# Cross-attention and routed FFN block: first and last batch with orders of their own, spare PSUM banks, smaller weight pieces, identity transposes

## The chip, the core and the metric

The kernel runs on one core of a Trainium2 chip. The metric is the device time of one execution in microseconds (us). The engines are TensorE (PE; matrix products and transposes; its loading of weights is PEld), VectorE (DVE), ScalarE (ACT), GpSimd (POOL) and SyncE (SP), which issues the DMAs. Each runs its own instruction list in order, and they meet at semaphores.

## What is computed

For each of 16 batches of x (256 x 256) with a context of the same shape: causal attention with 16 heads of 64 (queries from the layer-normed x, keys and values from the context), added with a gate; then a routed block in which only the 128 highest-scoring of the 256 rows go through a second attention (16 heads of 16) and a gated FFN (width 682) and are added back.

```python
x = x + jnp.tanh(g_xattn[0]) * _L0_xattn_ref(ctx_1024, _layernorm(x, axis=-1), ctx_1024, ...)   # keys, queries, values
x = x + jnp.tanh(g_ffn[0]) * _L0_ffn_ref(_layernorm(x, axis=-1), ...)
...
_, idx = jax.lax.top_k(scores, CAP)                    # CAP = 128 of 256 rows
h = rmsnorm(x_sel, g1); qkv = (h @ W_qkv.T)            # 16 heads of 16, causal softmax -> o
x_attn = o @ W_out.T
h2 = rmsnorm(x_sel + x_attn, g2)
x_ff = jax.nn.silu(h2 @ W1.T) * (h2 @ W2.T) @ W3.T
x_proc = x_sel + x_attn + x_ff                         # scattered back to the rows idx
```

## The kernel before, in words

Every product of full precision is three products of a high and a low part (`product`, L456): ScalarE writes the rounded high part (`high`, L897), VectorE the rest (`low`, L1198). The program writes one list per engine by hand. `iteration(i, ahead, now, before, tail, weights)` on each engine interleaves three batches: batch i's attention (`now`), the first half of the routed block of batch i - 1 (`before`: ranking F1 and F2, gather F3, qkv F4 and F5, scores F6, softmax transposes F7), and the second half for batch i - 2 (`tail`: F8 attention output, F10, F11, gate products F12 in three column chunks, F13 transposes, F14 the product with W3, F15 the scatter). `ahead` prepares batch i + 1: `prep_stats` on VectorE, `prep` (L341, L343) and `prep_z` (L251, the centring) on GpSimd, the transposes `prep_Tx` (L466) and `prep_Tc` (L475) on TensorE, and its first projection. The last calls are `iteration(B)` and `iteration(B + 1)`, in which little else is left to interleave.

The attention of a batch is eight pairs of heads p. `proj(p)` makes q and k into one PSUM bank (bkQK), `qk_copy` (L1220) takes it out, `scores` (L514) goes to bkS, `mask_min` (L1229) and `exp` (L921) make the softmax, `recip` its factors, `normalise` (L383) on GpSimd scales, `p_T0` (L525) and `p_T1` (L534) transpose, `pv` (L547, L549) multiplies with v, `wo` the output projection of four pairs. `v_proj(half, t)` makes v for eight heads and half the rows, in bank bkW.

The routed block has banks bkA, bkB, bkC. F6 (L637) makes the scores of four head groups r, two at a time, in bkB and bkA; `V6` masks (L1322), `A6` exponentiates (L972, into `sf`, which holds two groups), `V8` takes reciprocals, `f_norm` (L377, GpSimd) scales, F7 (L646) transposes, `A7` copies (L978). So F6 of groups 2 and 3 waits for A7 of 0 and 1. Each F12 chunk fills bkC and waits until the one before has been taken out by `A12` (L984) and `V12` (L1340, L1343). F13 (L693) and F14 use bkC too. `rms1` and `rms2` (L392, L396) on GpSimd make the factors of the two norms; `rms1` needs `V2b`, which needs F2's gathered rows.

In the first batch the weights are brought into shape as well: eight raw pieces of 1024 columns (`raw_hi` on ScalarE, `raw_lo` on VectorE; q, k, v for eight heads each, then the others), and 22 units (`weight_unit`, L576, transposes two or four blocks, then `weight_hi`, L1011, and `weight_lo`, L1377 and L1382). The raw copies lie where w1X to w3X will be, so units from W1 on wait until all raw pieces are done. VectorE begins only when GpSimd has built its constants. Before iteration 1 TensorE waits for all units.

## Time and profile before

| | us |
|---|---|
| median of 3 runs | 1068.95 |
| lowest, highest | 1068.43, 1071.94 |
| the profiled execution | 1069.3 |
| its span, first to last instruction | 1067.6 |
| TensorE busy | 1009.8 (95%) |
| VectorE, ScalarE, GpSimd busy | 685.7, 653.2, 413.9 |
| mean granted clock of TensorE | 0.986 |

The page gives busy shares over the whole span. The other views split them by stage: busy time of each engine in a window, waits by who ended them, the timeline of an engine, and the chain of work that ended last. A TensorE row with "[0.68 <-POOL ...]" was preceded by 0.68 us in which TensorE did nothing. Busy times of several overlapping matmuls are merged.

### The profile page before, as it was taken

How to read it: one execution, taken by the hardware profiler on the slowest of the kernel's cores; microseconds unless marked ns; L12 is line 12 of the kernel's file. 1: busy time of each engine (PE TensorE's matmuls, PEld its weight loads, DVE VectorE, ACT ScalarE, POOL GpSimd, SP SyncE). 2: the span in 40 equal slices, each digit the busy share in tenths (PEclk: the TensorE clock that was granted, in tenths of full speed). 3: DMA queues.
4: the chain of work that ended last, by engine and by line, in shares of the span. 5: the costliest groups of instructions: out<-in, count | busy, mean ns of one | idle time of the engine just before them, and what ended most of it. 6: DMA issues, size and time to landing. Idle time of an engine off the chain costs nothing.

```text
span 1067.6 us, 24079 instructions
## 1 busy us (share of the span) xinstructions
PE 1009.8 (95%) x8596; PEld 874.4 (82%) x8596; DVE 685.7 (64%) x2981; ACT 653.2 (61%) x2256; POOL 413.9 (39%) x767
## 2 busy tenths in 40 slices
PE   4899999999999999999999999999999999999775
PEld 3677788888888888888888888888888888888654
DVE  3766676676667666666666667676675767666532
ACT  3764856576575757657575665757566575757451
POOL 1334525344352534335353534434253343434220
PEclk9999999999999999999999999999999999999987
DMA  8210000101001010100001010000101010000000
GB/s 220 76 65 2 31 1 2 41 2 41 2 5 37 1 41 2 41 2 13 29 2 41 2 41 2 22 21 1 41 1 41 2 36 6 1 21 2 11 10 10
DMA packets 34822, 25.79 MB, mean 24 GB/s; under 512 B 14524, under 2 KB 34448, under 8 KB 34704
## 3 DMA queue, kind: packets, MB, share of 16 engines
q1 hardware_dynamic: 34704, 24.26, 7.6%
q8 instruction: 69, 1.13, 0.4%
q14 instruction: 49, 0.40, 0.1%
HBM read 20.06 MB, written 4.19 MB: 23 GB/s over the span
## 4 chain that ended last, share of the span: by engine, by line
PE 69%; POOL 11%; ACT 10%; DVE 8%; issue 1%; DMA 0%; SPq 0%; POOLq 0%; DVEq 0%; ACTq 0%
PE bkQK L456 13%; PE bkW L456 11%; PE bkC L456 9%; PE bkS L514 7%; PE bkO L547 5%; ACT pm L921 5%; PE bkA L456 3%; POOL xin L251 3%; POOL pm L383 3%; POOL stage L377 3%; PE bkO L525 2%; PE bkO L526 2%; PE bkO L549 2%; PE bkO L534 2%; PE bkB L637 2%; PE bkA L646 2%
## 5 line engine op out<-in xcount | busy, mean ns | idle before, releaser
L383 POOL TENSOR_SCALAR pm<-pm,ri 128x256 f32<-128x256 f32 (+1 forms) x512 | 211.1, 431 | 406.8 <-DVE ri L1234 406.8
L921 ACT ACTIVATE pm<-pm,mn 128x256 f32<-128x256 f32 (+1 forms) x512 | 226.0, 447 | 31.7 <-DVE mn L1229 31.7
L1229 DVE CUSTOM_DVE_ANT_0 pm<-bkS,mask 128x256 f32<-128x256 f32 (+1 forms) x512 | 151.8, 352 | 16.2 <-PE bkS L514 16.2
L897 ACT ACTIVATE p0F<-bkO 128x512 f32<-128x512 f32 x128 | 75.7, 592 | 86.2 <-PE bkO L526 85.4
L456 PE MATMUL bkQK<-zX,wqX 128*128 128x256 f32 x768 | 122.9, 296 | 2.9 <-DVE wkX L1198 2.9
L514 PE MATMUL bkS<-qkF 64*128 64x256 f32 (+1 forms) x1024 | 119.0, 351 | 0.0
L972 ACT ACTIVATE stage<-stage,mf 128x128 f32<-128x128 f32 x256 | 99.4, 392 | 23.5 <-DVE mf L1322 23.5
L456 PE MATMUL bkQK<-cX,wkX 128*128 128x256 f32 x768 | 113.4, 284 | 0.0
L514 PEld LDWEIGHTS bkS<-qkF 64*128 64x128 f32 x1024 | 88.6, 187 | 30.1 <-issue 22.5
L1238 DVE COPY p1F<-bkO 128x256 f32<-128x256 f32 x128 | 54.0, 422 | 85.6 <-PE bkO L534 84.4
L456 PE MATMUL bkW<-wvX,cX 128*128 128x512 f32 x384 | 104.8, 409 | 3.0 <-DVE wvX L1198 1.9
L1198 DVE TENSOR_TENSOR oX<-bkO,oX 128x256 fp32r<-128x256 f32 x128 | 53.9, 421 | 78.7 <-ACT oX L897 78.7
L456 PEld LDWEIGHTS bkQK<-zX,wqX 128*128 128x128 f32 x768 | 100.5, 192 | 3.5 <-DVE wkX L1198 3.3
L456 PEld LDWEIGHTS bkQK<-cX,wkX 128*128 128x128 f32 x768 | 101.7, 192 | 0.2 <-DVE cX L1198 0.2
L456 PE MATMUL bkW<-woX,oX 128*128 128x256 f32 x768 | 99.6, 286 | 0.3
L377 POOL TENSOR_TENSOR stage<-stage,rif 128x512 f32<-128x512 f32 x64 | 66.5, 1040 | 84.1 <-DVE rif L1328 84.1
L921 ACT ACTIVATION_READ_ACCUMULATOR pm<-pm,mn 128x1 f32 x512 | 98.4, 192 | 0.0
L456 PEld LDWEIGHTS bkW<-woX,oX 128*128 128x128 f32 x768 | 93.8, 191 | 0.9 <-issue 0.7
L1220 DVE COPY qkF<-bkQK 128x512 f32<-128x512 f32 x128 | 86.9, 679 | 4.1 <-PE bkQK L456 4.1
L547 PE MATMUL bkO<-p0F,vF 128*64 128x256 f32 x512 | 83.5, 403 | 3.2 <-issue 2.8
L897 ACT ACTIVATE oX<-bkO 128x256 fp32r<-128x256 f32 x128 | 48.8, 381 | 59.0 <-PE bkO L549 58.8
L456 PEld LDWEIGHTS bkW<-wvX,cX 128*128 128x128 f32 x384 | 68.2, 191 | 15.4 <-DVE wvX L1198 2.2
(168 smaller groups left out, 2065.8 us busy)
## 6 DMA issues: line engine op xcount, KB each, us to landing
xin<-in_x SPq DMA_DIRECT2D x16, 256.0 KB, 2.9
cin<-in_ctx SPq DMA_DIRECT2D x16, 256.0 KB, 3.3
x<-in_x SPq DMA_DIRECT2D x16, 256.0 KB, 3.8
out<-stage SPq DMA_DIRECT2D x16, 256.0 KB, 2.2
stage<-in_L_ffn_W SPq DMA_DIRECT2D x2, 640.0 KB
raw<-in_L_xattn_Wq SPq DMA_DIRECT2D x4, 256.0 KB, 5.6
raw<-in_L_xattn_Wk SPq DMA_DIRECT2D x4, 256.0 KB, 4.8
raw<-in_L_xattn_Wv SPq DMA_DIRECT2D x4, 256.0 KB, 4.1
```

The costliest lines, as they stand in the source:

```text
L377: eng.tensor_tensor(sf[:, r % 2, :, :], sf[:, r % 2, :, :], w, ALU.mult).then_inc(fnm, 1)
L383: eng.tensor_scalar(blk[:, o:o + w], blk[:, o:o + w], ri[:, p % 2, j:j + 1], 1.0, ALU.mult, ALU.mult).then_inc(nm, 1)
L456: mm = eng.matmul(dst, lhs(a), rhs(c), start=(start and k == 0), stop=(stop and k == n - 1))
L514: mm = eng.matmul(bkS[:, hh, o:o + w], qkF[r, 0, qt * P:(qt + 1) * P], qkF[r, 1, 0:w], start=True, stop=True)
L547: eng.matmul(bkO[r, 0:S], vF[:, half, 0, cols], p0F[:, hh, :], start=True, stop=False)
L897: eng.activation(dst, src, ACT.Copy).then_inc(done, 1)
L921: eng.activation(blk[:, o:o + w], blk[:, o:o + w], ACT.Exp, bias=mn[:, p % 2, j:j + 1], scale=-1.0, accum_out=sm[:, p % 2, j:j + 1]).then_ ...
L972: eng.activation(sf[:, r % 2, t, :], sf[:, r % 2, t, :], ACT.Exp, bias=mf[:, hd:hd + 1], scale=-1.0, accum_out=sumf[:, hd:hd + 1]).then_in ...
L1198: eng.tensor_tensor(dst, src, f32(hi), ALU.subtract).then_inc(done, 1)
L1220: eng.tensor_copy(qkF[:, :, :], bkQK[:, :].rearrange("p (a s) -> p a s", a=2)).then_inc(qk_cp, 1)
L1229: eng.tensor_tensor_reduce(blk[:, o:o + w], src, mask[:, 2 * P - w:2 * P], 1.0, 3e38, ALU.add, ALU.min, mn[:, p % 2, j:j + 1]).then_inc(sm ...
L1238: eng.tensor_copy(p1F[:, :, :], bkO[:, S:2 * S].rearrange("p (h q) -> p h q", h=2)).then_inc(p1_cp, 1)
```

## The change

All engines' lists are written out: one for batch 0, one loop for batches 1 to 14, one for batch 15 and what follows. In batch 0 the q and k weights of the first eight heads come in pieces of four heads (ten raw pieces in place of eight), and all raw pieces are loaded ahead of W_qkv and W_out. The context of batch 0 is transposed ahead of x, into bank bkO. The waits for constants move to their users, and the wait for all units to F1 of batch 0. In batch 15 the second half of the F6 scores goes to the bkS banks, its softmax to `pm`, the second and third F12 chunk and the second F13 part to bkS; there is a second buffer for A12's output. `warm(n, ...)` issues n transposes of the identity into bkQK: 24 in batch 0, 16 between F7 of batch 14 and the last `wo`, and 148 behind it. In the loop, `prep` and `prep_z` stand ahead of `ln2` on GpSimd and `prep_stats` behind the second mask on VectorE; F12(., 2) comes behind `p_T0(i, 3)`, F7(., 3) behind the next batch's first `v_proj`, `rms1` ahead of `normalise(i, 3)`.

In the lists below the removed lines of the old `iteration` functions are left out; lines without a mark are in both.

```diff
-        eb = stage0[:, 1024 + NF * P:1024 + NF * P + 228]
+        eb = (stage0[:, 1024 + NF * P:1024 + NF * P + 228], sb("eb1", [P, 228]))
...
+        def heads(w, dst, lo, n):
+            return (w[lo:lo + n].rearrange("h (c p) e -> p c h e", p=P), dst[:, :, :, lo * HD:(lo + n) * HD])
+
+        def out_rows(half):
+            return (Wo[half * 512:(half + 1) * 512, :].rearrange("(c p) d -> p c d", p=P), woX[:, :, half * 4:half * 4 + 4, :])
+
+        head_raw = [heads(Wq, wqX, 0, 4), heads(Wk, wkX, 0, 4), heads(Wv, wvX, 0, 8), heads(Wq, wqX, 4, 4), heads(Wk, wkX, 4, 4),
+               heads(Wq, wqX, 8, 8), heads(Wk, wkX, 8, 8), heads(Wv, wvX, 8, 8), out_rows(0), out_rows(1)]
+        raw_sem = [w_q0, w_k0, w_v0, w_q1, w_k1, w_q2, w_k2, w_v1, w_o0, w_o1]
+        raw_cols = [0, 512, 1024, 2048, 2560, 3072, 4096, 5120, 6144, 7168, 8192]
+        NRAW = len(head_raw)
...
+        def c_bank(b):
+            return bkO if b == 0 else bkW
+
+        def score_banks(b, g):
+            if b == B - 1 and g == 1:
+                return bkS[:, 0, :], bkS[:, 1, :]
+            return bkB[:, :], bkA[:, :]
+
+        def f_scores(b, r):
+            if b == B - 1 and r >= 2:
+                return pm[:, r % 2, 0:512].rearrange("p (t k) -> p t k", t=4)
+            return sf[:, r % 2, :, :]
+
+        def gate_bank(b, j):
+            if b == B - 1 and j > 0:
+                return bkS[:, j - 1, :]
+            return bkC[:, :]
...
-            for n in range(3):
+            for n in range(5):
...
+            for n in range(5, NRAW):
+                load_raw(n)
...
+            prep(0)
+            normalise(0, 0)
+            normalise(0, 1)
+            normalise(0, 2)
+            normalise(0, 3)
+            normalise(0, 4)
+            normalise(0, 5)
+            zero_w3_rest()
+            prep(1)
+            prep_z(1)
+            normalise(0, 6)
+            normalise(0, 7)
...
+            for i in range(1, B - 1):
+                normalise(i, 0)
+                normalise(i, 1)
+                if i > 1:
                     rms2(i - 2)
+                prep(i + 1)
+                prep_z(i + 1)
+                ln2(i - 1)
+                normalise(i, 2)
+                y_low(i - 1)
+                rms1(i - 1)
+                normalise(i, 3)
+                keep_y(i - 1)
+                normalise(i, 4)
+                normalise(i, 5)
+                f_norm(i - 1, 0)
+                f_norm(i - 1, 1)
+                normalise(i, 6)
+                f_norm(i - 1, 2)
+                f_norm(i - 1, 3)
+                normalise(i, 7)
...
+            def warm(n, done, step):
+
+                if done > 0:
+                    eng.wait_ge(qk_cp, done)
+                else:
+                    eng.wait_ge(id1, 1)
+                for _ in range(n):
+                    eng.transpose(bkQK[:, 0:P], ident[:, :], ident[:, :])
...
-                if b == 0 and p == 4:
-                    eng.wait_ge(wl, 5)
+                if b == 0 and p in (0, 2, 4):
...
+                if b == 0:
+                    eng.wait_ge(ul, NU)
...
-                if g == 1:
+                if g == 1 and b < B - 1:
                     eng.wait_ge(fpf, b * 4 + 2)
+                even, odd = score_banks(b, g)
...
+                if r >= 2 and b == B - 1:
+                    eng.wait_ge(fpf, b * 4 + r - 1)
...
-                else:
+                elif b < B - 1:
                     eng.wait_ge(fgl, b * 3 + j)
-                product(bkC[:, 0:w], [(lambda a, c=c: h2X[:, a, c, :], lambda a, c=c: w1X[:, a, c, o:o + w]) for c in range(NC)])
-                product(bkC[:, 256:256 + w], [(lambda a, c=c: h2X[:, a, c, :], lambda a, c=c: w2X[:, a, c, o:o + w])
+                bank = gate_bank(b, j)
...
+            warm(9, 0, 'prep_Tc 0')
+            prep_Tc(0)
+            warm(4, 0, 'prep_Tx 0')
+            prep_Tx(0)
+            warm(11, 0, 'proj 0 0')
+            proj(0, 0)
+            scores(0, 0)
+            proj(0, 1)
+            v_proj(0, 0, 0)
+            scores(0, 1)
+            proj(0, 2)
+            p_T0(0, 0)
+            v_proj(0, 0, 1)
+            p_T1(0, 0)
+            scores(0, 2)
+            pv(0, 0)
+            p_T0(0, 1)
+            proj(0, 3)
+            p_T1(0, 1)
+            pv(0, 1)
...
+            for i in range(1, B - 1):
+                v_proj(i, 0, 0)
+                if i > 1:
+                    F7(i - 2, 3)
+                pv(i - 1, 6)
+                scores(i, 0)
+                if i > 1:
                     F8(i - 2)
+                p_T0(i - 1, 7)
+                proj(i, 1)
+                p_T1(i - 1, 7)
+                v_proj(i, 0, 1)
+                pv(i - 1, 7)
+                scores(i, 1)
+                if i > 1:
                     F10(i - 2)
+                p_T0(i, 0)
+                proj(i, 2)
+                p_T1(i, 0)
+                wo(i - 1, 1)
+                pv(i, 0)
+                scores(i, 2)
+                if i > 1:
                     F11(i - 2)
+                p_T0(i, 1)
+                proj(i, 3)
+                p_T1(i, 1)
+                if i > 1:
                     F12(i - 2, 0)
+                pv(i, 1)
+                scores(i, 3)
+                F1(i - 1)
+                v_proj(i, 1, 0)
+                if i > 1:
                     F12(i - 2, 1)
+                p_T0(i, 2)
+                proj(i, 4)
+                p_T1(i, 2)
+                F2(i - 1)
+                pv(i, 2)
+                scores(i, 4)
+                F3(i - 1)
+                proj(i, 5)
+                p_T0(i, 3)
+                if i > 1:
                     F12(i - 2, 2)
+                F4(i - 1)
+                p_T1(i, 3)
+                if i > 1:
                     F13(i - 2, 0)
+                v_proj(i, 1, 1)
+                pv(i, 3)
+                scores(i, 5)
+                F5(i - 1)
+                proj(i, 6)
+                p_T0(i, 4)
+                F6(i - 1, 0)
+                p_T1(i, 4)
+                wo(i, 0)
+                pv(i, 4)
+                scores(i, 6)
+                if i > 1:
                     F13(i - 2, 1)
+                F7(i - 1, 0)
+                p_T0(i, 5)
+                proj(i, 7)
+                p_T1(i, 5)
+                F7(i - 1, 1)
+                prep_Tx(i + 1)
+                pv(i, 5)
+                F6(i - 1, 1)
+                scores(i, 7)
+                p_T0(i, 6)
+                prep_Tc(i + 1)
+                if i > 1:
                     F14(i - 2)
+                p_T1(i, 6)
+                proj(i + 1, 0)
+                F7(i - 1, 2)
+                if i > 1:
                     F15(i - 2)
...
+            F11(B - 2)
+            warm(5, 128, 'wo 15 1')
+            wo(B - 1, 1)
+            F12(B - 2, 0)
+            warm(17, 128, 'F12 14 1')
+            F12(B - 2, 1)
+            F1(B - 1)
+            warm(24, 128, 'F2 15')
+            F2(B - 1)
+            warm(5, 128, 'F3 15')
+            F3(B - 1)
+            F12(B - 2, 2)
+            F4(B - 1)
+            F13(B - 2, 0)
+            warm(3, 128, 'F5 15')
+            F5(B - 1)
+            warm(2, 128, 'F13 14 1')
+            F13(B - 2, 1)
+            F6(B - 1, 0)
+            F6(B - 1, 1)
+            warm(26, 128, 'F7 15 0')
+            F7(B - 1, 0)
+            warm(4, 128, 'F14 14')
+            F14(B - 2)
+            F7(B - 1, 1)
+            F7(B - 1, 2)
+            warm(3, 128, 'F7 15 3')
+            F7(B - 1, 3)
+            warm(6, 128, 'F8 15')
+            F8(B - 1)
+            F15(B - 2)
+            warm(2, 128, 'F10 15')
+            F10(B - 1)
+            warm(5, 128, 'F11 15')
+            F11(B - 1)
+            warm(9, 128, 'F12 15 0')
+            F12(B - 1, 0)
+            F12(B - 1, 1)
+            F12(B - 1, 2)
+            warm(14, 128, 'F13 15 0')
+            F13(B - 1, 0)
+            F13(B - 1, 1)
+            warm(14, 128, 'F14 15')
+            F14(B - 1)
+            warm(14, 128, 'F15 15')
+            F15(B - 1)
...
+                if b == B - 1 and j == 2:
+                    eng.wait_ge(fgl, b * 3 + 1)
+                eng.activation(eb[j % 2][:, 0:w], gate_bank(b, j)[:, 0:w], ACT.Tanh, scale=rr[:, 1:2]).then_inc(fe, 1)
 
...
+            prep_hi_c(0)
+            prep_hi_x(0)
+            raw_hi(0)
+            raw_hi(1)
+            raw_hi(2)
+            raw_hi(3)
+            exp(0, 0)
...
+            for i in range(1, B - 1):
+                mask_min(i, 0)
+                p1_copy(i - 1, 7)
+                recip(i, 0)
+                qk_copy(i, 1)
+                if i > 1:
+                    V9(i - 2)
+                o_lo_(i - 1, 7)
+                mask_min(i, 1)
+                prep_stats(i + 1)
+                recip(i, 1)
+                p1_copy(i, 0)
+                if i > 1:
+                    V10(i - 2)
+                qk_copy(i, 2)
+                add_wo(i - 1, 1)
+                o_lo_(i, 0)
+                mask_min(i, 2)
+                if i > 1:
+                    V11(i - 2)
+                V0a(i - 1)
+                p1_copy(i, 1)
+                qk_copy(i, 3)
+                V0b(i - 1)
+                recip(i, 2)
+                if i > 1:
+                    V12(i - 2, 0)
+                mask_min(i, 3)
+                o_lo_(i, 1)
+                V1(i - 1)
+                p1_copy(i, 2)
+                V2(i - 1)
+                qk_copy(i, 4)
+                recip(i, 3)
...
```

## Rows read from the trace of the kernel before

**Rows 1.** Busy time by stage: start:end us, length, busy by engine (count), clock, DMA share, GB/s

```profile
0.00:27.00 27.00, 13.25 (x54) 10.52 (x55) 9.60 (x24) 9.36 (x18) 4.49 (x19) 1.00 0.85 222
27.00:54.00 27.00, 23.56 (x184) 18.82 (x183) 21.66 (x69) 20.59 (x59) 9.86 (x18) 1.00 0.26 81
...
216.00:432.00 216.00, 213.26 (x1850) 186.57 (x1849) 144.62 (x646) 139.91 (x491) 93.65 (x171) 1.00 0.05 16
...
999.00:1026.00 27.00, 18.47 (x130) 15.68 (x130) 14.65 (x59) 9.48 (x31) 5.95 (x8) 0.91 0.03 10
1026.00:1068.00 42.00, 24.97 (x158) 20.88 (x158) 11.41 (x39) 10.23 (x34) 4.03 (x5) 0.70 0.04 13
```

**Rows 2.** Waits of TensorE, 120 to 930: us in total, times, longest

```profile
PE bkA L646 <- POOL stage L377: 9.6, 14, 0.7
```

**Rows 3.** Timeline of POOL, one batch: start, length, what, idle before

```profile
488.79 2.44 POOL L251 TENSOR_SCALAR xin<-xin,mv,rsn 128x256 f32<-128x256 f32 x2
491.19 1.04 POOL L377 TENSOR_TENSOR stage<-stage,rif 128x512 f32<-128x512 f32 x1
```

**Rows 4.** Timeline of TensorE, the same batch and the next

```profile
492.29 0.66 PE L646 MATMUL bkA<-ident,stage 128*128 128x128 f32 x4 [0.68 <-POOL stage L377]
492.78 0.60 PE L466 MATMUL bkW<-ident,xin 128*128 128x128 f32 x4
...
496.90 2.39 PE L456 MATMUL bkC<-w3X,r1X 128*128 128x256 f32 x18
...
535.31 0.27 PE L525 MATMUL bkO<-ident,pm 128*128 128x128 f32 x1
```

**Rows 5.** Timeline of POOL, normalise 3 of the next batch

```profile
532.54 1.63 POOL L383 TENSOR_SCALAR pm<-pm,ri 128x256 f32<-128x256 f32 x4 [4.02 <-DVE ri L1234]
```

**Rows 6.** Timeline of TensorE, first 30 us

```profile
7.43 1.09 PE L466 MATMUL bkW<-ident,xin 128*128 128x128 f32 x4 [7.43 <-DVE xin L251]
...
14.01 1.65 PE L456 MATMUL bkQK<-zX,wqX 128*128 128x256 f32 x6 [2.89 <-DVE wkX L1198]
...
18.85 2.93 PE L456 MATMUL bkW<-wvX,cX 128*128 128x512 f32 x6 [1.92 <-DVE wvX L1198]
21.71 1.65 PE L514 MATMUL bkS<-qkF 64*128 64x256 f32 x8
...
24.73 0.87 PE L456 MATMUL bkQK<-cX,wkX 128*128 128x256 f32 x6
```

**Rows 7.** Timeline of DVE, first weight piece

```profile
7.98 1.23 DVE L1198 TENSOR_TENSOR wqX<-raw,wqX 128x1024 fp32r<-128x1024 f32 x1 [0.69 <-ACT wqX L897]
```

**Rows 8.** Timeline of ScalarE, first high part of z

```profile
8.56 0.60 ACT L897 ACTIVATE zX<-bkW 128x512 fp32r<-128x512 f32 x1 [0.61 <-PE bkW L466]
```

**Rows 9.** Timeline of TensorE, projection 5 and first product of batch 1

```profile
48.43 0.96 PE L456 MATMUL bkQK<-zX,wqX 128*128 128x256 f32 x6
...
74.92 1.65 PE L456 MATMUL bkW<-wvX,cX 128*128 128x512 f32 x6 [1.13 <-DVE w3X L1382]
```

**Rows 10.** Chain that ended last, from 985 on: start, length, what

```profile
993.58 1.75 ACT pm L921 x8
...
1023.38 3.20 ACT stage L972 x16
...
1032.26 3.20 ACT stage L972 x16
```

**Rows 11.** Timeline of TensorE, end

```profile
1043.09 0.93 PE L456 MATMUL bkC<-w1X,h2X 128*128 128x228 f32 x6 [0.93 <-DVE h2X L1198]
...
1049.20 1.62 PE L456 MATMUL bkC<-w1X,h2X 128*128 128x226 f32 x6 [1.46 <-DVE stage L1343]
...
1053.56 1.12 PE L693 MATMUL bkC<-ident,stage 128*128 128x128 f32 x4 [1.46 <-DVE stage L1343]
...
1057.70 4.21 PE L456 MATMUL bkC<-w3X,r1X 128*128 128x256 f32 x18 [0.93 <-DVE r1X L1198]
1063.40 0.74 PE L707 MATMUL bkC<-r2X,permT 128*128 128x256 f32 x4 [1.48 <-DVE r2X L1198]
```

1260 lines of the change are left out of this document (623 added, 637 removed).

## The prediction

> **What bounds the kernel now.** I read the busy times by stage first [rows 1]. In the long middle TensorE works 213.26 of 216 us, while DVE has 145, ACT 140 and POOL 94: there TensorE's own work is the time, and only its 2.7 us of idle can be had. At the ends it is not. In the first 27 us it works 13.25 us, in the next 27 it works 23.56, and of the last 69 us (999 to 1068) only 43.4. So some 25 us of idle lie behind 999, 14 in the first 27 and 3.4 in the next. The last window has a second loss: its mean granted clock is 0.70, so much of what TensorE does there runs at the lower of its two levels, 1.2 GHz in place of 2.4. The first products are as slow, though the column shows 1.00 there: six of 256 columns take 1.65 us at 14.01 and 0.87 from 24.73 [rows 6].
>
> Then the waits of TensorE between 120 and 930 [rows 2]: practically one, F7 on a tile of POOL, 14 times, 0.7 us each. POOL's timeline names the cause [rows 3]: the centring of the next batch's x, 2.44 us from 488.79, stands just ahead of the second softmax scaling (`f_norm` 1, 1.04 us from 491.19); TensorE comes to F7(.,1) at 491.6 and stands 0.68 us until that scaling ends [rows 4].
>
> So there are three parts to cost: the head, the repeated batch, and the tail. Reordering changes no amount of matmul work; it can only remove idle time, the cold clock and refills.
>
> **The repeated batch (i = 1 to 14).** `prep` and `prep_z` move on POOL from between the scalings to behind `normalise(i, 1)`. Their input is there: the statistics move up on DVE as well, behind `mask_min(i, 1)`, and x is loaded an iteration ahead. `f_norm` 1 then ends 2.44 us earlier, 1.8 us before TensorE comes for it. That removes 14 x 0.69 = 9.6 us. Moving F7(.,3) behind the next `v_proj` (three engines' orders) adds a `v_proj` between F7(.,2) and F7(.,3), and F8 waits for both of their ACT copies, which now stand behind ACT's copy of that `v_proj`; pv and scores lie between, so I cost it at nothing.
>
> What is late next? The new order makes three places tight. (a) `p_T0(i, 3)` comes before F12(.,2), so 1.4 us earlier than now, where normalise 3 ends 1.2 us before it (532.54 + 1.63 against 535.31 [rows 4, 5]); and POOL now does `rms1` ahead of normalise 3, and `rms1` waits for F2's result. Queued behind it are `normalise(i, 3)`, `keep_y` and all scalings; TensorE waits for the first. By the slots of the batch in the rows it ends about 533.6 and is wanted at 533.9: 0.2 to 0.3 us of slack. (b) F2 wants the permutation when DVE, which now does `mask_min(i, 3)` before the ranking, has just finished: slack nil. (c) F15 follows V14 and A14 directly: slack nil. Nothing in the trace shows these waits, so they are bounded: 0 each, or about 0.3 us in all, half of the stall that goes away. I take 0.1 per batch, near the lower end, since the slots still close: 14 x (0.69 - 0.1) = 8.3 us. Bounds 5 and 9.6.
>
> **The head.** Now the first projection starts at 14.01, 6.6 us behind the transposes of x at 7.43 [rows 6]; it waits for the low parts of full 1024-column pieces, which take 1.23 us each on DVE [rows 7], and context was transposed only after z's low part. Now pieces of 512 columns and a bank of its own for the context take their place. From the transposes at 7.43: 1.1 us cold, ACT's high part of z 0.6 [rows 8], the first weight piece about 0.55 on ACT and 0.65 on DVE (half of the 1024-column ones and a fixed share), z low 0.65, c low 0.65, second piece 0.65: 12.3. The k half ends at 13.1 against 16.95. The big step comes behind it: scores(0,0) no longer stands after `v_proj`, which waited for wv until 18.85; the first scores start near 13.8, against 21.71 now. 24 identity transposes go into the gaps. Four take 1.09 us cold (0.22 apart) and 0.60 warm (0.11 apart) [rows 4, 6]: 24 x 0.22 = 5.3 us, in gaps of TensorE between 2.7 us (identity built) and 12, so they cost nothing unless they overrun the arrival of z.
>
> After that DVE and ACT bound the head: in 27 to 54 they have 21.66 and 20.59 us of work [rows 1], and all the weight pieces and 22 units are still to be done by them in about the same total. Following the new orders of all engines with these durations (a pair's exponentials 1.75 us [rows 10], its scaling 1.63 [rows 5], its projection about 1.45 of TensorE [rows 9]), the second score set falls at 19, projection 3 at 27, and projection 5 at 40.7, where it is 48.43 now [rows 9]: 7.7 us earlier. But three units fewer have been done by then, about 0.6 us each on DVE: that gives back 1.8. On the other hand the wait for the last w3 unit (1.13 us in front of `v_proj(1, 0, 0)` at 74.92 [rows 9]) goes, since the wait for all units stands at F1 now. Sum 7.0, and 0.5 more from the smaller gaps of batch 1: 7.5 us. Bounds: 3.9 us (only the first product's gain stays) and 11 (TensorE without idle after 13). I take 7.5, from the hand walk.
>
> **The tail.** Nothing changes in amount before `wo(15, 1)`; 16 identity transposes there (1.8 us warm) fall where TensorE idles now too. I count nil, plus or minus 1. Behind `wo` the chain is latency (adding, statistics, ranking) with the same durations; F1 and F2 come some 0.3 us later for order, F12(14,1), (14,2) run warm: 0.4 gained until F6(15, 0).
> Then three steps. First: F6(15,1) uses spare banks and pm for its scores, so it needs no copies of the first group. Now the exponentials are 3.20 us at 1023.38, and the other 3.20 us at 1032.26 [rows 10]: between starts lie 8.88 us, where there will be 3.1: 5.7 us gained. ACT then runs 16 in a row (6.2 us), and the last scaling ends 1.3 us later, as now.
> Second: the gate. The third F12 now starts 6.11 us behind the first, each waiting for the DVE step of the one before, and from the start of the first to F13 it is 1053.56 - 1043.09 = 10.47 [rows 11]. With banks of their own they run back to back, 3 x 1.55 = 4.6, and then come ACT and DVE with what they take between two of them now (half of 6.11, less 1.6): 6.1. Gain 4.4, of which about 1.3 is clock (the half product takes 1.62 us at 1049.20 and 0.93 at 1043.09). F13's two parts are no longer in series: F13 to F14 4.14 becomes 2.3, gain 1.8.
> Third: F14 takes 4.21 us cold [rows 11] and 2.39 warm [rows 4]: 1.8 gained. The rest to the end is unchanged (F15 at 1063.40 is as long, V15, then the store).
> Sum 0.4 + 5.7 + 4.4 + 1.8 + 1.8 = 14.1; less 0.4 for the identity transposes that end just behind the event they cover: 13.7. Bounds: 10.6 with F14 and F12 cold, 15.
>
> The identity transposes keep TensorE busy while it waits; that they hold the clock is shown by no row, since no stretch of this trace is transposes alone. For it: the clock fell only in stretches with long idles and stays 1.00 where it is busy [rows 1]. The Trainium skill, TensorE: Matmul & The Clock Gate (Part 1), says the throttled state is the default and activity releases it; by that the mean of 0.70 goes to 1. Against it, the skill's Perfetto Trace Analysis (Transposes) says that transposes have "special mux logic to skip arithmetic", which leaves open whether they count; by that the rival below holds. Neither enters the sum.
>
> **Sum.** 7.5 + 8.3 + 13.7 = 29.5 us from the profiled execution's 1069.3 (span 1067.6): 1039.8. The median is 1068.95, 0.35 below; predicted 1039.5.
>
> **Rivals.**
> A, the clock is not held: identity transposes don't count as work. Then F8 to F15 all run cold, and each filling lasts twice its gap. On the chain behind F8 are 64 of them, 64 x 0.11 = 7 us of overrun, and their products, 11 us warm, take 22; so the tail loses 4.3 us (13.7 - 7 - 11) instead of gaining 13.7, and the head gains 1.5 less: 1069.3 - 6.0 - 8.3 + 4.3 = 1059. Speaks against it: with TensorE idle a third of the time behind 999, still only some 30 of 69 us ran at 1.2 GHz (means 0.91 and 0.70 [rows 1]), so little more activity should do.
> B, DVE and ACT bound the head: gain 3.9 there, the rest as forecast: 1043. For it: both are 80% busy in 27 to 54; against it: less than 0.8 is needed to keep the hand walk.
> C, the wait of F7 is replaced by (a), (b) or (c) in full: nothing gained in the middle, 1048. For it: three slacks near nil; against it: each is short by tenths at most.
> D, the other side: `rms1` ahead of normalise 3 makes POOL wait for F2 in each batch, and TensorE waits in turn, so F2 of the next batch is late as well. It decides from (7.5 + 9.6 + 13.7)/14 = 2.2 us of new waits a batch; at 2.6 us it gives 1069.3 - 30.8 + 36.4 = 1075. Speaks against it: POOL has half of each batch free, and the slack is a few tenths, not microseconds, short.
>
> **How the numbers follow.** Forecast 0.66, B 0.10, C 0.11, A 0.09, D 0.04. All bounds on their good side (11, 9.6, 15, 1) give 1033, all on their bad side (3.9, 5, 10.6, -1) 1051. The range takes these in, and B (1043) and C with them: 1032 to 1051, leaving out A and D, 0.13. A change of 0.3% is 3.2 us, about what this kernel's measurement can tell from none. Only D is slower or equal: faster 0.95, within 0.02, slower 0.03.
>
> **What would show it.** First scores near 14 us; projection 5 near 41; `v_proj(1,0,0)` near 68. No wait of F7 on POOL in the middle; if C or D holds, TensorE waits on pm (L525) or the permutation each batch. Behind the last `wo`: 16 exponentials without a gap, three F12 in under 5 us, F14 in 2.4 us; granted clock near 1.00 after 999. A clock of 0.5 in the fillings is A. An order that stalls a whole engine in the first batch would make the prediction wrong on the high side, and hidden refill losses inside TensorE's busy time on the low side.

## The result and the profile after

| | us |
|---|---|
| changed kernel, median of 4 runs (range) | 1028.12 (1027.84 to 1028.42) |
| kernel before, median of 4 runs (range) | 1070.25 (1068.43 to 1071.94) |
| ratio to before, 95% interval | 0.9607 (0.9587 to 0.9627) |
| span of the profiled execution, before, after | 1067.6, 1026.1 |
| predicted | 1039.5, range 1032 to 1051 |

The kernel before ran twice near 1069 and twice near 1072, so a gain against it is known to some 2 us. Faster, as forecast, but by 41.5 us of span where the sum had 29.5, and so below the range. The page of the changed kernel: TensorE's row of part 1, then its busy tenths and clock in the 40 slices.

```profile
PE 1009.1 (98%) x8784; PEld 883.8 (86%) x8784; DVE 688.6 (67%) x2983; ACT 646.1 (63%) x2258; POOL 416.9 (41%) x767
...
PE   7899999999999999999999999999999999999998
...
PEclk9999999999999999999999999999999999999999
```

TensorE's busy time is where it was (1009.8 before), though 188 identity transposes have come in, some 20 us at 0.109 us each. About as much has gone out: 14 x 0.5 us in the repeated batch (its period less the listed wait, 61.23, is now 60.73), and by this estimate the rest as products at the lower clock. The busy times by stage, columns as in [rows 1]:

```profile
0.00:27.00 27.00, 19.06 (x124) 15.73 (x125) 14.17 (x45) 14.15 (x33) 7.77 (x25) 1.00 0.94 248
27.00:54.00 27.00, 25.02 (x191) 20.52 (x189) 22.06 (x71) 19.26 (x57) 7.01 (x18) 1.00 0.26 79
...
336.00:552.00 216.00, 216.00 (x1915) 189.88 (x1915) 144.90 (x648) 141.46 (x506) 88.64 (x162) 1.00 0.07 21
...
957.00:1026.00 69.00, 64.26 (x594) 57.41 (x592) 34.51 (x140) 30.80 (x106) 16.76 (x23) 1.00 0.04 13
```

Against [rows 1]: the idle time of the first 27 us fell from 13.75 to 7.94, the 2.74 in 216 us of the middle to nothing, and in the last 69 us the clock is 1.00. The waits of TensorE from 120 to 911, the view of [rows 2], have no row at all now. The chain of waits of the last 26 us gives 26.7% to the identity transposes (L492); that does not make them a cost. VectorE's last gate step ends at 1015.12 + 0.45 = 1015.57 and F13 starts at 1015.62, so the 14 transposes ahead of it held nothing up: a chain that sees no idle time cannot tell a filler from work.

To find the 41.5 us I took the starts of the same instructions in both traces. The first transpose of the next batch's x, `prep_Tx`, serves as the mark between two batches:

| stretch | before | after | gain | predicted |
|---|---|---|---|---|
| start to `v_proj(1, 0, 0)`, with the `pv(0, 6)` that moved behind it | 74.92 | 64.28 + 0.87 | 9.8 | 7.5 |
| from there to `prep_Tx(2)` | 47.60 | 45.92 | 1.7 | 8.3, with the next row |
| `prep_Tx(2)` to `prep_Tx(15)` | 803.76 | 788.12 | 15.6 | |
| batch 15 to `wo(15, 1)` | 75.83 | 76.44 | -0.6 | 0 |
| `wo(15, 1)` to the end | 65.45 | 50.45 | 15.0 | 13.7 |

(After: 111.07 - 65.15 = 45.92.) Three quarters of what was missed, 9.0 of 12.0 us, lie in the repeated batch, whose period fell from 61.92 to 60.73: 1.19 us, though its idle time could give only 0.69.

### The profile page after: what moved, and what is told of

It reads as the page before. It is cut to its first block, busy times and chain, and to the rows that moved or that the text cites. A ratio compares the mean times of both kernels' runs of the same rounds, so it can differ in the third digit from the quotient of the medians.

```text
span 1026.1 us, 24467 instructions
## 1 busy us (share of the span) xinstructions
PE 1009.1 (98%) x8784; PEld 883.8 (86%) x8784; DVE 688.6 (67%) x2983; ACT 646.1 (63%) x2258; POOL 416.9 (41%) x767
## 4 chain that ended last, share of the span: by engine, by line
PE 95%; DVE 2%; ACT 1%; issue 0%; POOL 0%; DMA 0%; ACTq 0%; DVEq 0%; POOLq 0%
PE bkQK L481 17%; PE bkW L481 17%; PE bkS L555 10%; PE bkC L481 9%; PE bkO L588 7%; PE bkA L481 4%; PE bkO L566 3%; PE bkB L681 3%; PE bkO L575 3%; PE bkO L567 3%; PE bkO L590 3%; PE bkQK L492 2%; PE bkB L701 2%; PE bkB L692 1%; PE bkA L692 1%; PE bkC L741 1%
## 5 line engine op out<-in xcount | busy, mean ns | idle before, releaser
L481 PE MATMUL bkQK<-zX,wqX 128*128 128x256 f32 x768 | 122.6, 295 | 1.3 <-DVE zX L1370 1.3
L481 PE MATMUL bkQK<-cX,wkX 128*128 128x256 f32 x768 | 112.9, 283 | 0.6 <-DVE wkX L1370 0.5
L1112 ACT ACTIVATE stage<-stage,mf 128x128 f32<-128x128 f32 x248 | 96.0, 391 | 17.7 <-DVE mf L1499 17.7
L481 PE MATMUL bkW<-wvX,cX 128*128 128x512 f32 x384 | 103.3, 404 | 0.9 <-DVE wvX L1370 0.9
L481 PEld LDWEIGHTS bkQK<-cX,wkX 128*128 128x128 f32 x768 | 100.9, 191 | 1.1 <-issue 0.5
L481 PEld LDWEIGHTS bkQK<-zX,wqX 128*128 128x128 f32 x768 | 99.1, 189 | 2.3 <-DVE zX L1370 1.6
L481 PE MATMUL bkW<-woX,oX 128*128 128x256 f32 x768 | 99.5, 286 | 0.0
L481 PEld LDWEIGHTS bkW<-woX,oX 128*128 128x128 f32 x768 | 93.7, 191 | 0.4 <-DVE oX L1370 0.3
L481 PEld LDWEIGHTS bkW<-wvX,cX 128*128 128x128 f32 x384 | 67.4, 189 | 12.1 <-DVE wvX L1370 1.1
```

What stands on the lines that cost most here:

```text
L481: mm = eng.matmul(dst, lhs(a), rhs(c), start=(start and k == 0), stop=(stop and k == n - 1))
L1112: eng.activation(f_scores(b, r)[:, t, :], f_scores(b, r)[:, t, :], ACT.Exp, bias=mf[:, hd:hd + 1], scale=-1.0, accum_out=sumf[:, hd:hd + 1 ...
```

## Experiments

All kernels ran beside the kernel before, whose medians were 1068.8 to 1070.0.

### Where the middle's 1.19 us a batch come from

**The changed kernel with the old loop** (the lists of batches 1 to 14 on all engines in the old order, first and last batch as changed):

```diff
-            for i in range(1, B - 1):
-                normalise(i, 0)
-                normalise(i, 1)
-                if i > 1:
-                    rms2(i - 2)
-                prep(i + 1)
-                prep_z(i + 1)
...
+            iteration(1, ahead=True, now=True, before=True)
+            for i in range(2, B - 1):
+                iteration(i, ahead=True, now=True, before=True, tail=True)
```

> The changed kernel with the old order of all four engines in batches 1 to 14; head, batch 15 and everything behind it as changed. If the middle accounts for its whole difference in the traces (the batch period 61.92 against 60.73 us, 13 times, and up to 4 us in batch 1): 1028.1 + 15.5 to 19.5 = 1044 to 1048. If much of the gain seen there was really carried over from the head (work done earlier, room for the middle): about 1030 to 1040.

1046.77 us (1046.71 to 1046.84), ratio 0.9781 (0.9764 to 0.9797), inside the 1044 to 1048 expected. The period is 61.92 again and the wait of F7 is back. So the loop's orders are worth 18.65 us, and all else 22.7.

**The kernel before with only the centring and the statistics early:**

```diff
+                if ahead and not weights:
+                    prep(i + 1)
+                    prep_z(i + 1)
                 if before:
                     ln2(i - 1)
...
+                if ahead and not weights:
+                    prep_stats(i + 1)
+                if now:
                     p1_copy(i, 0)
```

> The kernel before, with one part of the change alone: in batches 1 to 14 prep and prep_z stand ahead of ln2 on GpSimd and prep_stats behind the second mask on VectorE. Theory 1 (a wait of TensorE costs more than its idle column, because the drain of the product ahead of it counts as busy): the start-to-start step in front of F7(.,1) falls from 0.96 to 0.11 us, 0.85 us a batch, 14 x 0.85 = 11.9 us, so about 1058. Theory 2 (the idle column is the whole cost, as predicted): 14 x 0.69 = 9.6 us, about 1060.5. Rival: the wait is replaced by another one, nothing gained, 1070.

(At their old places the three now stand under `if weights`, for the first batch alone.) 1059.71 us (1059.27 to 1060.77), ratio 0.9903 (0.9888 to 0.9918), period 61.27: between the two theories, and the time does not tell them apart, because the move made a wait of its own. The waits of TensorE in its middle:

```profile
PE bkB L587 <- DVE sc L1280: 3.1, 13, 0.2
```

F7's wait went, and a new one came: the statistics now stand on VectorE ahead of the scaling that F1 wants. F7's transposes start 0.109 us behind the ones before them, where it was 0.956: 0.85 less. F1's start 0.51 behind theirs, where it was 0.20: 0.31 more, of which 0.24 is listed. Net 0.54 of the period's 0.65. The size by start times, 0.85, is not the 0.69 of the idle column, so I wanted the wait alone.

**The kernel before with GpSimd's preparation of x moved alone,** the centring `prep_z` behind both scalings and `prep`, which makes its factors, behind `normalise(i, 5)`:

```diff
-                if ahead:
-                    prep(i + 1)
                 if now:
                     normalise(i, 5)
+                if ahead:
+                    prep(i + 1)
                 if before:
                     f_norm(i - 1, 0)
+                    f_norm(i - 1, 1)
                 if ahead:
                     prep_z(i + 1)
-                if before:
-                    f_norm(i - 1, 1)
```

> The kernel before with one step of POOL moved and nothing else: in the repeated batch normalise(i, 5) comes first, then prep, both softmax scalings f_norm 0 and 1, and the centring prep_z behind them. By the rows of before the scales of the first softmax are there at 486.98 and 487.56, so f_norm 1 ends near 489.2 in place of 492.23, 2.4 us ahead of F7(.,1), and the centring near 491.6, just as TensorE would come for it (492.78 less the wait that goes). Theory: a wait of TensorE costs its idle time and the 0.16 us of drain that count as busy, so the period falls from 61.92 by 0.85 us to 61.07, and 14 batches bring the median from 1069.5 to 1057.6, bounds 1057 to 1058.5. Rival: the idle column is the whole wait, 0.69 a batch: 1059.3 to 1060.3. Third: the centring now comes too late for the transposes of x and gives back 0.1 to 0.4 us a batch, with a hidden or listed wait there: 1060 to 1064.

1056.07 us (1055.08 to 1056.74), ratio 0.9867 (0.9848 to 0.9887): 13.9 us from one engine's order (13.3 by the spans of the profiled executions), a third of the change's gain, and more than the bounds of 1057 to 1058.5. The timeline of its GpSimd (both scalings, then the centring) and of TensorE (last old transposes, F7(., 1), transposes of x):

```profile
480.29 2.04 POOL L377 TENSOR_TENSOR stage<-stage,rif 128x512 f32<-128x512 f32 x2 [0.86 <-DVE rif L1327]
482.32 2.43 POOL L251 TENSOR_SCALAR xin<-xin,mv,rsn 128x256 f32<-128x256 f32 x2
...
484.42 0.38 PE L533 MATMUL bkO<-ident,pm 128*128 128x128 f32 x2
484.63 0.60 PE L645 MATMUL bkA<-ident,stage 128*128 128x128 f32 x4
```

The period is 61.00, 0.92 less. The second of the two L533 transposes starts 0.11 before F7. In the kernel before it started 0.956 before: 0.68 of listed idle [rows 4], and 0.27 in which it drained and is counted busy, of which only 0.11 would have passed anyway. So a wait costs its idle time and 0.16 more. The four transposes behind a wait are 0.055 slower together as well (0.66 against 0.60 as a block), and the block of F7 that follows scores starts 0.017 closer to them: 0.85 + 0.055 + 0.017 = 0.92. All other differences are of 0.02 us or less and cancel. The third case, too late for x's transposes, did not come: the centring ends at 484.75 and they start at 485.07. The rest is the first batch, whose order moved too (`prep_Tx(1)` 65.30 to 64.10), less 1.0 us behind the last `wo`, where this kernel and the one above take 66.4 and the kernel before 65.45; why was not tried.

One more wait is hidden in the old order. `pv(i, 2)` wants `p1_copy`, which stands on VectorE behind `mask_min(i, 3)`; here, in one batch:

```profile
461.39 0.42 DVE L1237 COPY p1F<-bkO 128x256 f32<-128x256 f32 x1
461.91 0.65 PE L546 MATMUL bkO<-p0F,vF 128*64 128x256 f32 x4
```

It starts 0.293 behind F2's last transpose, 0.10 after the copy, with 0.02 us of idle time; in the changed kernel it starts 0.203 behind, 0.16 after the copy. So this wait costs 0.09 a batch (0.07 in the kernel before, by 0.273), and no list of waits shows it.

**The changed kernel with the centring back between the scalings:**

```diff
-                prep(i + 1)
-                prep_z(i + 1)
                 ln2(i - 1)
...
                 normalise(i, 4)
+                prep(i + 1)
                 normalise(i, 5)
                 f_norm(i - 1, 0)
+                prep_z(i + 1)
                 f_norm(i - 1, 1)
```

> The changed kernel with the centring of the next batch's x put back on POOL where it was before: prep behind normalise(i, 4), prep_z between the two softmax scalings; the statistics on DVE stay early, all orders of TensorE, DVE and ACT as changed. In the changed kernel f_norm 1 ends at 471.73 and TensorE takes F7(.,1) at 473.64; 2.44 us of centring ahead of it make it about 0.2 late once the semaphore is counted, so F7(.,1) waits 0.1 to 0.4 us in each batch. Theory, the idle column undersizes a wait of TensorE, because the 0.27 us that the last transpose takes to drain are counted busy where the next would have started 0.11 us behind it: each batch loses 0.16 us more than its idle time, so with W of idle the period grows from 60.73 by W + 0.16, by some 0.3 to 0.5 us, 1032 to 1035 in all. Rival, the idle column is the whole loss: the period grows by W alone and the time is 1029.5 to 1033, less than theory by 2.2 us at the same W. Either way the early centring alone is worth far less in the new order than the 0.85 us a batch that the wait cost in the old one.

1030.52 us (1030.35 to 1030.62), ratio 0.9634 (0.9616 to 0.9653); period 60.91, 0.18 longer. TensorE's waits in the middle are an empty list here too, so W is nil and the loss is all of the hidden kind. The wait was shorter than either side had assumed, hence the time below 1032; with W nil the rival leaves no loss at all, and the theory 0.16. GpSimd and TensorE there:

```profile
471.49 2.44 POOL L265 TENSOR_SCALAR xin<-xin,mv,rsn 128x256 f32<-128x256 f32 x2
473.89 1.04 POOL L391 TENSOR_TENSOR stage<-stage,rif 128x512 f32<-128x512 f32 x1
...
474.65 0.38 PE L575 MATMUL bkO<-ident,pm 128*128 128x128 f32 x2
474.99 0.65 PE L692 MATMUL bkA<-ident,stage 128*128 128x128 f32 x4
```

and the same two rows in the changed kernel:

```profile
473.42 0.38 PE L575 MATMUL bkO<-ident,pm 128*128 128x128 f32 x2
473.64 0.60 PE L692 MATMUL bkA<-ident,stage 128*128 128x128 f32 x4
```

The scaling ends at 474.93, and the transposes start at 474.99, 0.34 behind the pair in place of 0.22. But the pair ends at 474.65 + 0.38 = 475.03, so the wait shows no idle time. The 0.12 and the 0.055 of the slower block make the 0.18. It also tells the two causes apart: the new order comes to F7(., 1) later in the batch, and with it alone most of the wait would have gone.

**The changed kernel with three pairs parted,** each `pv` and `scores` that stand together:

```diff
                 pv(i - 1, 7)
-                scores(i, 1)
                 if i > 1:
                     F10(i - 2)
+                scores(i, 1)
...
-                v_proj(i, 1, 1)
                 pv(i, 3)
+                v_proj(i, 1, 1)
                 scores(i, 5)
...
                 pv(i, 4)
-                scores(i, 6)
                 if i > 1:
                     F13(i - 2, 1)
+                scores(i, 6)
```

> The changed kernel with three pairs of TensorE steps of the loop parted again: scores(i,1) behind F10, scores(i,6) behind F13(.,1), scores(i,5) behind v_proj. Each adds one change of operand shape (full 128-row products, 64-row scores, 64-column pv) per batch. Theory: each change costs about 0.09 us (0.20 us from start to start in place of 0.11), 3 x 0.09 x 14 = 3.9 us, 1032. Rival: only waits cost time and the neighbour does not matter: 1028.

1038.26 us (1038.08 to 1038.54), ratio 0.9701 (0.9687 to 0.9716): 10.1 us slower, with the same instructions and again an empty list of waits. The period grew by 0.74. That is far more than the 3.9 us I gave it, and not pure: `pv(i, 3)` now starts 0.40 behind the last transpose of F13, where 0.20 is usual, so about 0.2 of it looks like a hidden wait. So one pair alone:

**One pair parted** (the first of the three edits):

> The changed kernel with one pair parted in the repeated loop: F10(i-2) between pv(i-1,7) and scores(i,1) in place of behind both; nothing else. It adds one change between full products and the 64-row or 64-column ones per batch, with the same instructions. Theory: such a change costs TensorE about 0.2 us in place of 0.03 to 0.12 at the neighbours it has now, and no wait is needed for it: the period grows from 60.73 by 0.1 to 0.2 us, 1029.5 to 1031, with no idle time listed. Rival: what the three parted pairs lost (0.74 us a batch, 1038.26) was mostly waits of single operations, and a change of shape is free: within 0.05 us a batch, 1028 to 1028.8.

1030.75 us (1030.21 to 1030.84), ratio 0.9636 (0.9620 to 0.9651), period 60.91: 0.18 a batch. TensorE from F10 (L481 into bkA) on, first here, then in the changed kernel:

```profile
432.20 0.98 PE L481 MATMUL bkA<-woutX,hX 128*128 128x256 f32 x6
433.11 0.92 PE L555 MATMUL bkS<-qkF 64*128 64x256 f32 x8
433.97 0.33 PE L566 MATMUL bkO<-ident,pm 128*128 128x128 f32 x1
434.13 0.27 PE L567 MATMUL bkO<-ident,pm 128*128 128x128 f32 x1
```

```profile
431.25 0.92 PE L555 MATMUL bkS<-qkF 64*128 64x256 f32 x8
432.11 0.98 PE L481 MATMUL bkA<-woutX,hX 128*128 128x256 f32 x6
432.92 0.27 PE L566 MATMUL bkO<-ident,pm 128*128 128x128 f32 x1
433.03 0.27 PE L567 MATMUL bkO<-ident,pm 128*128 128x128 f32 x1
```

Between the starts, transposes follow F10's last product after 0.12 us, but scores after 0.20 (0.165 to the second transpose there, 0.109 here); `pv` to F10 takes 0.245, scores to F10 0.202. Summed over the neighbours that differ, 0.19. In the traces some 0.20 stands at each change to or from the 64-row scores, the 64-column `pv`, the 16-row F6 and F8's 32 columns, 0.109 between transposes, 0.028 from transposes to a full product (the product behind that one then starts 0.20 later, not 0.12) and 0.12 back. The new loop has one such change fewer (28 for 29), F6 sits once between transposes, and `v_proj` has transposes behind it once, in place of F6 or scores. From the moved centring to the changed kernel the period falls by 0.27 (61.00 to 60.73): 0.09 is the hidden wait of `pv(i, 2)`, and some 0.18 is left for the order of neighbours. That remainder was read, not tried piece by piece.

### The head

**Without the 24 identity transposes of batch 0** (the three calls of `warm` removed):

```diff
-            warm(9, 0, 'prep_Tc 0')
...
-            warm(4, 0, 'prep_Tx 0')
...
-            warm(11, 0, 'proj 0 0')
```

> The changed kernel without the 24 identity transposes of the head (9, 4 and 11 around the transposes of context and x, ahead of the first projection); all else as changed. Theory, they hold the clock there: the four transposes of x take 1.1 us in place of 0.63 and the first two projections of 256 columns 1.6 to 1.9 us each in place of 0.98 and 0.95; the first scores come 1.5 to 2.5 us later than at 13.10, projection 5 about 2 us later than at 39.97, and the time is 1029.5 to 1031. Rival, the dense work behind 10 us brings the clock up by itself and DVE and ACT set the time of the head: Tx(1) (the transposes of x for batch 1, at 58.66 in the changed kernel) moves by less than 0.6 us, 1028 to 1028.8. Middle and end as in the changed kernel in both.

1029.28 us (1028.93 to 1030.16), ratio 0.9621 (0.9605 to 0.9636): 1.2 us slower, between theory and rival. The first projection there, q then k, then the next q:

```profile
10.42 1.65 PE L481 MATMUL bkQK<-zX,wqX 128*128 128x256 f32 x6 [2.53 <-DVE zX L1367]
11.87 1.48 PE L481 MATMUL bkQK<-cX,wkX 128*128 128x256 f32 x6
...
14.98 0.97 PE L481 MATMUL bkQK<-zX,wqX 128*128 128x256 f32 x6
```

So the products are slow where forecast, and the clock is up by itself by 14.98: `prep_Tx(1)` comes 1.05 us later. A part of that is scatter: in the traces of eight kernels with the changed head, `prep_Tx(1)` starts at 58.61 to 58.67 in four and at 58.95 to 59.26 in the other four, in which x's first transposes take 0.84 to 1.09 us in place of 0.63. The gain of these 24 is thus 0.5 to 1.1 us by the traces. These are the head's rows in the changed kernel, with the starts that the prediction named:

```profile
6.92 0.63 PE L502 MATMUL bkW<-ident,xin 128*128 128x128 f32 x4 [0.39 <-DVE xin L265]
...
10.08 0.98 PE L481 MATMUL bkQK<-zX,wqX 128*128 128x256 f32 x6 [1.33 <-DVE zX L1370]
11.37 0.95 PE L481 MATMUL bkQK<-cX,wkX 128*128 128x256 f32 x6 [0.31 <-DVE wkX L1370]
...
13.10 0.92 PE L555 MATMUL bkS<-qkF 64*128 64x256 f32 x8 [0.78 <-DVE qkF L1392]
...
39.97 0.72 PE L481 MATMUL bkQK<-zX,wqX 128*128 128x256 f32 x4
...
64.28 0.94 PE L481 MATMUL bkW<-wvX,cX 128*128 128x512 f32 x3
```

Until 6.92 TensorE had done nothing but transposes, and those of x take 0.63 us there, the time at full clock; without the identity transposes they take 1.09. In all eight traces the first projection, which only transposes precede, runs at full clock (0.97 to 0.98 us). So transposes alone brought the clock up.

**The first piece of wq ahead of x on ScalarE:**

```diff
             prep_hi_c(0)
-            prep_hi_x(0)
             raw_hi(0)
+            prep_hi_x(0)
             raw_hi(1)
```

> The changed kernel with one step of ACT moved: the high half of the first piece of wq is taken ahead of the high half of x (ACT is idle from 6.43 to 7.58, DVE from 6.76 to 8.73). Theory: if the weight has landed by then, DVE takes wq's low half at about 7.1 in place of 8.73, x's low half at about 8.2 in place of 9.34, and the first projection starts at 9.0 to 9.4 in place of 10.08; Tx(1) comes up to 0.7 us earlier and the time is 1027.3 to 1027.8. Rival, the weight lands after 7 us, and ACT holds x's high half back behind it: first projection within 0.3 us of 10.08 or later, no change (1028 to 1028.6).

1026.87 us (1026.74 to 1027.39), ratio 0.9598 (0.9583 to 0.9613): below the changed kernel, whose runs do not reach down to it, and better than the 1027.3 to 1027.8 expected. The first projection starts at 8.90 in place of 10.08, `prep_Tx(1)` at 57.49 in place of 58.66. The 1.2 us gained near 10 us are still there in full 50 us later, as they should be in a head that ScalarE and VectorE bound.

**More of these gaps filled,** first ScalarE's list, then VectorE's:

```diff
             prep_hi_c(0)
-            prep_hi_x(0)
             raw_hi(0)
+            prep_hi_x(0)
             raw_hi(1)
...
+            raw_hi(4)
             exp(0, 0)
+            raw_hi(5)
             v_copy(0, 0, 0)
-            raw_hi(4)
-            raw_hi(5)
...
+            prep_lo_c(0)
             raw_lo(0)
             prep_lo_x(0)
-            prep_lo_c(0)
             raw_lo(1)
+            raw_lo(2)
             qk_copy(0, 0)
+            raw_lo(3)
             mask_min(0, 0)
-            raw_lo(2)
+            raw_lo(4)
             recip(0, 0)
             qk_copy(0, 1)
-            raw_lo(3)
-            raw_lo(4)
```

> The changed kernel with the first weight pieces put into the gaps of the head: on ACT the first piece of wq ahead of x's high half, the second piece of wk ahead of the first exponentials and the next of wq ahead of the copy of v; on DVE context's low half first, then wq, x, wk and the piece of wv, all ahead of the first copy of q and k, and the second pieces of wq and wk around the first mask_min. TensorE's order is the changed kernel's. DVE is idle 1.13 us twice between 10 and 13 us and 1.5 us ahead of 18.23 in the kernel with wq's piece first (1026.87). Theory: DVE and ACT bound the head, so their gaps filled bring Tx(1) 0.7 to 2 us further up from 57.49 there, 1025 to 1026.2. Rival: the head is bound by the landing of the weights and of what TensorE makes, so later gaps grow by as much: 1026.6 to 1027.2.

1024.92 us (1024.86 to 1025.09), ratio 0.9582 (0.9564 to 0.9601), `prep_Tx(1)` at 55.85. This is the fastest version, 3.2 us below the changed kernel. Its first projections and scores:

```profile
8.95 0.98 PE L481 MATMUL bkQK<-zX,wqX 128*128 128x256 f32 x6 [0.21 <-DVE zX L1370]
9.77 0.88 PE L481 MATMUL bkQK<-cX,wkX 128*128 128x256 f32 x6
11.91 0.92 PE L555 MATMUL bkS<-qkF 64*128 64x256 f32 x8 [1.26 <-DVE qkF L1392]
```

### The tail

**Without the 164 identity transposes of batch 15 and what follows:**

```diff
-            warm(1, 128, 'F6 14 1')
...
-            warm(17, 128, 'F12 14 1')
...
-            warm(14, 128, 'F15 15')
```

> The changed kernel without the 164 identity transposes of batch 15 and behind it; the head's 24 stay. If they hold the clock (theory 1): granted clock falls to 1.2 GHz in parts behind 980, F14 and the gate products double there, 4 to 8 us lost less 0.5 us of overrun that goes: 1032 to 1036. Rival: the order alone keeps TensorE busy enough; clock stays at 2.4 GHz, and 1027.6 to 1028.

1031.33 us (1031.19 to 1033.59), ratio 0.9641 (0.9627 to 0.9656). They are worth 3.2 us, less than the 4 to 8 expected; by the traces 3.0 lie behind the last `wo`, the stretch from there being 53.4 us in place of 50.45. Busy times and clock in two stretches behind the last `wo`, and, from its timeline, F14 of batch 14:

```profile
996.00:1004.00 8.00, 4.81 (x47) 4.18 (x47) 4.69 (x37) 6.25 (x32) 2.92 (x3) 0.67 0.00 1
1010.00:1030.00 20.00, 10.06 (x75) 8.57 (x73) 7.59 (x17) 3.13 (x8) 0.55 (x1) 0.99 0.08 26
```

```profile
1002.12 3.93 PE L481 MATMUL bkC<-w3X,r1X 128*128 128x256 f32 x18
```

The clock fell where TensorE waited for the ranking and the exponentials (F14 took 3.93 us, 2.42 with the transposes), in two stretches: 988 to 992, at a mean of 0.57, and 1000 to 1006, at 0.50, which is the lower level, 1.2 GHz, and then 0.61; between them, from 992 to 996, it was 1.00, 2.4 GHz. It was back at full speed for the gate, though nothing filled its waits. From the first F12 of batch 15 to the end both kernels take 16.20 us; the 3.0 us lie ahead of it.

**The gate of batch 15 on one bank:**

```diff
         def gate_bank(b, j):
-            if b == B - 1 and j > 0:
-                return bkS[:, j - 1, :]
             return bkC[:, :]
...
-                elif b < B - 1:
+                else:
                     eng.wait_ge(fgl, b * 3 + j)
...
-                elif b < B - 1:
+                else:
                     eng.wait_ge(fg_lo, b * 2 + 1)
```

> The changed kernel with the gate of batch 15 on one PSUM bank again: each F12 of the last batch waits for the DVE step of the one before, as in every other batch; orders and identity transposes stay. By the prediction's sum the spare banks gave 4.4 us less 1.3 that was clock in the gate, and part of the 1.8 us in F13: 3 to 4.5 us slower, 1031 to 1032.5, with the third F12 starting about 5 us behind the first in place of 3. Rival, ACT and DVE behind the gate set the time anyway and the three products merely wait elsewhere: under 1.5 us, below 1029.6.

1032.84 us (1032.67 to 1035.83), ratio 0.9659 (0.9640 to 0.9679), 0.3 above the range. The second and third F12 and the second part of F13:

```profile
1013.18 0.93 PE L479 MATMUL bkC<-w1X,h2X 128*128 128x228 f32 x6 [1.46 <-DVE stage L1519]
...
1016.24 0.93 PE L479 MATMUL bkC<-w1X,h2X 128*128 128x226 f32 x6 [1.46 <-DVE stage L1519]
...
1021.37 0.44 PE L739 MATMUL bkC<-ident,stage 128*128 128x128 f32 x2 [1.41 <-DVE r1X L1368]
```

From the first F12 to F13 it is 9.18 us, against 5.74: 3.4; from F13 to F14 3.79 against 2.40: 1.4. The 4.8 us are the gain of the banks alone, at full clock.

**The feature scores of batch 15 on one pair of banks:**

```diff
         def score_banks(b, g):
-            if b == B - 1 and g == 1:
-                return bkS[:, 0, :], bkS[:, 1, :]
             return bkB[:, :], bkA[:, :]
...
-                if g == 1 and b < B - 1:
+                if g == 1:
                     eng.wait_ge(fpf, b * 4 + 2)
...
             F6(B - 1, 0)
-            F6(B - 1, 1)
             warm(26, 128, 'F7 15 0')
             F7(B - 1, 0)
             warm(4, 128, 'F14 14')
+            F7(B - 1, 1)
+            F6(B - 1, 1)
             F14(B - 2)
-            F7(B - 1, 1)
             F7(B - 1, 2)
```

The softmax of the second half also goes back from `pm` to `sf`, and ScalarE and VectorE take the first group to its end before the second.

> The changed kernel with the feature scores of batch 15 on one pair of banks again: F6(15,1) waits for the copies of the first group, and the second eight exponentials come behind F7(15,0) and F7(15,1), as in the kernel before; the orders of TensorE, ACT and DVE around them as before, identity transposes kept. By the prediction's sum the spare banks gave 5.7 us; with the clock held the products between the two groups are shorter than there, so 4 to 5.7 us are lost: 1032 to 1034, the starts of the two groups of exponentials some 7.5 to 8.9 us apart in place of 3.1. Rival, DVE and POOL (scalings and copies) set the pace of the first group anyway and most of the gain was the clock: 1 to 2.5 us, below 1030.7.

1032.60 us (1032.11 to 1032.69), ratio 0.9650 (0.9632 to 0.9667). The second group of exponentials starts at 1003.81, 7.51 us behind the first (996.30); in the changed kernel 3.10:

```profile
995.94 0.40 ACT L1112 ACTIVATE stage<-stage,mf 128x128 f32<-128x128 f32 x1 [1.45 <-DVE mf L1499]
...
999.04 0.39 ACT L1112 ACTIVATE pm<-pm,mf 128x128 f32<-128x128 f32 x1
```

## Why the prediction was wrong

**The step that failed is the term of the repeated batch, 14 x (0.69 - 0.1) = 8.3 us; it measured 17.3.** The wait was undersized, two other gains were put at nothing, and a reserve taken off was not needed:
- The 0.69 was read from the idle column as the price of F7's wait. GpSimd's order alone, changed in the kernel before, shows 0.92: the column leaves out the drain of the transpose ahead (0.16) and the slower transposes behind a wait (0.055). 14 x 0.23 = 3.2 us. The sentence "TensorE works 213.26 of 216 us ... and only its 2.7 us of idle can be had" took busy time as work, and that was the bound of the whole middle.
- "Reordering changes no amount of matmul work; it can only remove idle time, the cold clock and refills" is right, but the refills got no price; the prediction itself names "hidden refill losses inside TensorE's busy time" as what would put it wrong on the low side. With the hidden wait of `pv(i, 2)` they are the other 0.27 a batch, 3.8 us: 0.09 the wait, some 0.18 the neighbours. That neighbours cost time without any idle is shown, 0.18 for one parted pair; how the remaining 0.18 divides among the new ones is not.
- The 0.1 taken off for the tight slots, 1.4 us, was not there. The slots were as tight as said: `normalise` 3 ends at 513.26 + 1.63 = 514.89 and its transposes start at 515.02, so 0.13 of slack where 0.2 to 0.3 was read. They held.

The remaining 0.6 lies in batches 1 and 2, which the single sum per batch does not describe.

**The head,** predicted 7.5, measured 9.8. Step by step the walk held, and was 0.8 too cautious up to projection 5: k half ready for the first scores at 13.10 (13.8 said), projection 5 at 39.97 (40.7). What failed is the 1.8 us to be given back by the three units that come later: from projection 5 to `v_proj(1, 0, 0)` it is 25.2 us with the moved `pv(0, 6)` counted, where it was 26.5. The gain of the removed wait (1.13) is there, and no price for the units. The 0.5 for smaller gaps of batch 1, which the sum counted here, falls into the next row of the table.

**Batch 15,** predicted nil, plus or minus 1: 0.6 us lost, the same in every kernel here with the new lists (76.42 to 76.44, and 76.63 behind the old loop), so not by the loop or the identity transposes. Its cause was not tried.

**The tail,** predicted 13.7, measured 15.0, and each term can be read off:

```profile
1009.88 0.93 PE L481 MATMUL bkC<-w1X,h2X 128*128 128x228 f32 x6
...
1013.33 0.83 PE L481 MATMUL bkS<-w2X,h2X 128*128 128x226 f32 x6
...
1015.62 0.66 PE L741 MATMUL bkC<-ident,stage 128*128 128x128 f32 x4
...
1018.02 2.42 PE L481 MATMUL bkC<-w3X,r1X 128*128 128x256 f32 x18
...
1021.93 0.74 PE L755 MATMUL bkC<-r2X,permT 128*128 128x256 f32 x4
```

With [rows 10, 11]: the two exponential groups 8.88 to 3.10 us apart, 5.8 gained (5.7 said); the gate 10.47 to 5.74, 4.7 (4.4); F13 to F14 4.14 to 2.40, 1.7 (1.8); F14 to F15 5.70 to 3.91, 1.8 (1.8); ahead of the exponentials 21.26 to 20.31, 0.95 (0.4); and no overrun (0.4 said). The undone parts fit: 4.8 for the gate's banks, 4.4 for the scores', 3.0 for the transposes, which leaves 2.8 of the 15.0 for the rest of the order, undone by no run. One reason was misplaced all the same. The sum put 1.3 + 1.8 us of clock into gate and F14 and let the identity transposes earn them. In the new order gate and F14 of batch 15 run at full clock even without them; what the transposes save, as large at 3.0, lies between the last `wo` and the gate. That the total came out right was luck in this.

**The rivals.** A, a clock that is not held, fell: the window with 0.67 above is 1.00 with the transposes. The Trainium skill, TensorE: Matmul & The Clock Gate (Part 1), says that the throttled state is the default and activity releases it; the trace agrees, and shows that transposes of the identity are activity in this sense. The Trainium skill's Perfetto Trace Analysis (Transposes), with the "special mux logic to skip arithmetic", left that open; here the clock stayed at 1.00 on them. B's number fell with the head's 9.8, though two of the runs bear out its mechanism: gaps filled on ScalarE and VectorE brought the head 1.2 and 2.8 us further up. C and D fell: no wait took F7's place in the changed kernel. Moved in the old order, the early statistics did make one, F1's, of 0.31 us: C's mechanism exists, and the new lists avoid it.

## What to carry to other kernels

Price a wait of TensorE by the start times on both sides of it, not by the idle column: here it costs 0.16 to 0.22 us more than is listed behind transposes and 0.07 behind scores, and one shorter than the drain is not listed at all. Where TensorE is busy throughout, compare neighbours: each further change to and from products of another shape costs some 0.1 to 0.2 us, so keep products of one shape together. Before rewriting all lists, move the step that ends the listed wait (13.9 of 42 us here), and in a head bound by the other engines fill their gaps with later work, however small.
